# Field-attention tower: another order of work at the seam of the first two blocks of pairs, and of the first copies and transposes

### What is the reference?

```python
inner = x[:, row] * x[:, col]                      # 512 x 528 x 128, x = gathered rows
fm = relu(einsum('bpd,ad->bpa', inner, attn_W) + attn_b)
scores = einsum('ba,bpa->bp', gnn_feature, fm)
attn = softmax(scores, axis=1)
z = concatenate([gnn_feature, einsum('bp,bpd->bd', attn, inner) * 100.0], axis=1)
h = relu(concatenate([z, gnn_feature], axis=1) @ W_top1 + b_top1)
y = relu(h @ W_top2 + b_top2) @ W_top3
```

### What does the change do?

TensorE, ScalarE and VectorE each finish slot 3, the last of the first block, ahead of what they do for slot 4: `split(3)` stands ahead of `direct(4)`, `relu_y(3)` ahead of the high part and first relu of slot 4, and `low_part(3)` ahead of the product of slot 4. The fourth and fifth group are transposed and copied in slots 1 and 3, not 0 and 2. `first_copy` is parted into staging copies and the copy to the full layout; of the first three groups the staging copies go ahead of the full copies of the second and third. Each of these three groups has a PSUM bank of its own, so the third group's transpose waits for no copy, and the wait for all three copies moves from ahead of `direct(0)` into `split(0)`. `keep_busy` behind the third group runs two matmuls, not one.

```diff
-P_SLOTS = (0, 2, 6, 8, 12, 14)
+P_SLOTS = (1, 3, 6, 8, 12, 14)
...
 # VectorE, turn n
-                if n + AHEAD < ALL:
+                last_of_first = n + AHEAD == BEGIN0[1]
+                if n + AHEAD < ALL and not last_of_first:
                     product(n + AHEAD)
...
                 if n + 1 < ALL:
                     low_part(n + 1)
+                if last_of_first:
+                    product(n + AHEAD)
...
 # ScalarE, ahead of the slots (first_copy before = stage_copy + first_copy)
             for g in range(BEFORE):
                 act.wait_ge(s_xpose, g + 2)
-                first_copy(g, XBANKS + g % 2)
+                stage_copy(g, XBANKS + g)
+                if g == 0:
+                    first_copy(g, XBANKS + g)
+            for g in range(1, BEFORE):
+                first_copy(g, XBANKS + g)
...
 # ScalarE, turn n
-                if n + 1 < ALL:
+                last_of_first = n + 1 == BEGIN0[1]
+                if last_of_first:
+                    relu_y(n)
+                elif n + 1 < ALL:
                     high_part(n + 1)
                     relu_x(n + 1)
...
                     act.wait_ge(s_xpose, g + 2)
+                    stage_copy(g, AUX)
                     first_copy(g, AUX)
...
-                relu_y(n)
+                if last_of_first:
+                    high_part(n + 1)
+                    relu_x(n + 1)
+                else:
+                    relu_y(n)
...
 # TensorE, ahead of the slots
             for g in range(BEFORE):
-                if g >= 2:
-                    pe.wait_ge(s_copied, g)
-                first_transposes(g, XBANKS + g % 2)
+                first_transposes(g, XBANKS + g)
                 if g != 1:
-                    keep_busy(2 - g // 2)
+                    keep_busy(2)
             pe.wait_ge(s_split_w, 3)
-            pe.wait_ge(s_copied, 1 + BEFORE)
+            pe.wait_ge(s_copied, 1)
...
 # split(n)
                 pe.wait_ge(s_high, n + 1)
+                if n == 0:
+                    pe.wait_ge(s_copied, 1 + BEFORE)
...
 # TensorE, turn n
-                if n + 1 < ALL:
+                last_of_first = n + 1 == BEGIN0[1]
+                if last_of_first:
+                    split(n)
+                elif n + 1 < ALL:
                     direct(n + 1)
...
-                split(n)
+                if last_of_first:
+                    direct(n + 1)
+                else:
+                    split(n)
```

More of the change, by code:

```diff
@@ L619, in _, with stage_copy @@
         def _(act):
-            def first_copy(g, bank):
+            def stage_copy(g, bank):
                 f, n = GROUPS0[g]
@@ L635, in first_copy @@
                         .then_inc(s_stage, 1)
+            def first_copy(g, bank):
+                f, n = GROUPS0[g]
+                src = pp[:, bank, 0:n * TILE].rearrange("p (f b) -> p b f", b=TILE)
                 dst = AP(tensor=emb[0], offset=f, ap=[[TILE * WIDE, 128], [WIDE, TILE], [1, n]])
```

### Where does the old version spend its time?

How to read it: one execution, slowest core, us unless ns; L and a number is a source line. 1 busy time by engine, 2 the same in 40 slices (tenths; PEclk the granted TensorE clock), 3 DMA queues, 4 the chain that set the end, 5 groups by cost and what they waited for, 6 DMA issues and landing times.

```text
span 621.2 us, 12414 instructions
## 1 busy us (share of the span) xinstructions
PE 600.6 (97%) x4995; PEld 443.3 (71%) x4995; DVE 567.9 (91%) x361; ACT 520.3 (84%) x646; POOL 226.6 (36%) x143
## 2 busy tenths in 40 slices
PE   3789999999999999999999999999999999999998
PEld 2679888877776777777766777777766777765765
DVE  3599999999999999999999999999999999999943
ACT  2879999999998898888898889978898878788641
POOL 6784788847888478888000000000000000000000
PEclk9899999999999999999999999999999999999999
DMA  2113111130114423121302000010002511002200
GB/s 64 43 40 153 33 33 34 35 153 23 32 34 111 161 60 73 33 67 31 141 0 79 22 22 23 22 44 1 2 1 70 165 43 43 22 1 87 64 36 14
DMA packets 44237, 32.86 MB, mean 53 GB/s; under 512 B 22867, under 2 KB 40534, under 8 KB 43670
## 3 DMA queue, kind: packets, MB, share of 16 engines
q1 hardware_dynamic: 39382, 15.03, 9.5%
q0 software_dynamic: 4800, 17.05, 8.6%
HBM read 20.98 MB, written 11.08 MB: 52 GB/s over the span
## 4 chain that ended last, share of the span: by engine, by line
PE 70%; DVE 14%; issue 12%; ACT 2%; POOL 1%; DMA 1%; DVEq 0%; ACTq 0%
PE pp L849 30%; PE pp L834 16%; PE pp L882 14%; DVE low L476 8%; DVE prod L433 4%; PE pp L892 4%; PE pp L800 2%; PE pp L925 1%; POOL rows L382 1%; PE pp L941 1%; DVE zT L502 1%; ACT fm L697 1%; PE pp L808 1%; DVE neg_max L516 0%; ACT high L689 0%
## 5 line engine op out<-in xcount | busy, mean ns | idle before, releaser
L697 ACT ACTIVATE fm<-pp,attn_b_sb 128x512 f32<-128x512 f32 (+9 forms) x396 | 313.8, 835 | 69.5 <-PE pp L849 45.9
L433 DVE TENSOR_TENSOR prod<-emb 128x2112 f32<-128x2112 f32 (+5 forms) x140 | 302.8, 2168 | 23.0 <-ACT emb L629 9.4
L476 DVE TENSOR_TENSOR low<-prod,high 128x1536 fp32r<-128x1536 f32 (+3 forms) x132 | 220.8, 1673 | 8.7 <-ACT high L689 7.9
L398 POOL DMA_INDIRECT rows<-in_tbl_dram,ids_sb x99 | 180.8, 1826 | 51.2 <-issue 29.3
L689 ACT ACTIVATE high<-prod 128x1536 fp32r<-128x1536 f32 (+3 forms) x132 | 189.2, 1433 | 2.5 <-DVE prod L433 2.4
L849 PE MATMUL pp<-high,w_hi 128*128 128x512 f32 (+3 forms) x396 | 172.5, 436 | 0.6 <-ACT fm L697 0.6
L834 PE MATMUL pp<-prod,wT 128*128 128x288 f32 (+5 forms) x528 | 160.8, 427 | 5.8 <-DVE prod L433 4.8
L849 PE MATMUL pp<-low,w_hi 128*128 128x512 f32 (+3 forms) x396 | 151.5, 383 | 0.3 <-DVE low L476 0.3
L849 PE MATMUL pp<-high,w_lo 128*128 128x512 f32 (+3 forms) x396 | 150.8, 381 | 0.0
L882 PE MATMUL pp<-fm,diag 128*32 128x264 f32 (+4 forms) x2816 | 129.5, 329 | 1.4 <-issue 1.3
L834 PEld LDWEIGHTS pp<-prod,wT 128*128 128x128 f32 x528 | 94.0, 190 | 51.5 <-issue 25.4
(11 more groups left out here) (74 smaller groups left out, 150.6 us busy)
## 6 DMA issues: line engine op xcount, KB each, us to landing
rows_scratch<-rows POOLq DMA_DIRECT2D x4, 2048.0 KB, 7.3
yrows<-rows_scratch SPq DMA_DIRECT2D x29, 256.0 KB
rows<-in_tbl_dram,ids_sb POOLq DMA_INDIRECT x132, 3.3
square_scratch<-square SPq DMA_DIRECT2D x4, 528.0 KB, 2.7
ymat<-square_scratch SPq DMA_DIRECT2D x116, 16.0 KB
rows<-in_W_top_dram SPq DMA_DIRECT2D x1, 768.0 KB, 5.3
emb<-rows_scratch SPq DMA_DIRECT2D x1, 768.0 KB, 8.5
square_scratch<-ytmp SPq DMA_DIRECT2D x1, 512.0 KB, 3.9
```

Of the source, the lines that this page charges most:

```text
L398: pool.indirect_dma_start(out=rows[:, f, :], out_offset=None, in_=tables[f], in_offset=bass.IndirectOffsetOnAxis(ap=ids_sb[:, t, f:f + 1], ...
L433: return nc.vector.tensor_tensor(o, a, b, ALU.mult)
L476: nc.vector.tensor_tensor(low[:, s, 0:YBANKS * sh.ycols].rearrange("p (c g i) -> p c g i", c=YBANKS, g=sh.rows), split_pairs(n), high[:, s ...
L697: return nc.scalar.activation(dst, src, ACT.Relu, bias=attn_b_sb[:, 0:1])
```

### What were the times without the change?

| | before |
|---|---|
| time, median of 3 | 623.09 us |
| profiled execution: its own time / its span | 623.02 us / 621.2 us |
| mean granted TensorE clock | 0.997 of full speed |
| TensorE busy | 600.6 us (97%) |
| VectorE busy | 567.9 us (91%) |
| ScalarE busy | 520.3 us (84%) |
| GpSimd busy | 226.6 us (36%) |
| chain that ended last | TensorE 70%, VectorE 14%, issue 12%, ScalarE 2% |

### Did it help?

About level: a run takes 0.40% more time than it did.

| | before | after |
|---|---|---|
| time, median of 6 runs | 622.58 us (621.78 to 623.37) | 625.28 us (624.44 to 625.49) |
| profiled execution: its own time / its span | 623.02 / 621.2 us | 625.06 / 623.3 us |
| mean granted TensorE clock | 0.997 | 0.995 |
| TensorE, VectorE, ScalarE busy | 600.6, 567.9, 520.3 us | 602.0, 567.8, 520.3 us |

The kernel became slower: ratio 1.0040, 95% interval 1.0028 to 1.0052. Engines do the same work as before; the difference is when, and at which TensorE clock.

The account below looks back on a forecast made before the run. It took TensorE as busy without a break from about 42 us, so early shifts reach the end. At slot 6's product +1.7 - 0.95 - 0.1 gave about +0.6 us, a little perhaps lost in slack; forecast 623.5 us, range 621.0 to 625.4.

Parts of the forecast that it names:

- likeliest case: Whole kernel: no measurable change, 623.5 us; chance of staying within 0.3% put at 0.65.
- a shift at the start reaches the end unchanged: TensorE from about 42 us: busy without a break, so an early gain or loss only shifts when that stretch begins.
- the first product starts at about 16.9 us: Start, VectorE: moving back a first copy of 0.65 us lets it start at about 16.9 instead of 17.16 us.
- slot 0's split comes over a microsecond earlier: Slot 0: the fourth group's transposes leave it, so its splits and relus come over a microsecond earlier.
- the clock may hold higher at 18 to 24 us: TensorE at 18 to 24 us, clock 0.72: one more filler matmul before it may give back up to 1.2 us.
- slot 4's product comes 1.7 us late: Seam: the fifth group's copies behind slot 3's relus end near 32.0 instead of 30.2 us; product starts 1.7 us later.
- slot 4's product no longer has slot 3's low part behind it: Seam, VectorE: 0.95 us, and 0.1 us of waits, leave the way from slot 4's product to slot 6's.
- mis-sized first term: Seam: the +1.7 us for slot 4's later product, in the sum of about +0.6 us at slot 6's product.
- the strongest way to slower: Before slot 4's product: TensorE idles about 3 us, its clock falls, 1.7 us on top, 625.3 us; slower had 0.18.

### Why was the prediction right in its mechanism and wrong in its likeliest case?

A few words first: the work goes in slots. VectorE multiplies pairs of fields (the product), TensorE runs its first matmuls on the product as it is, the rest is split into a high and a low part for further matmuls, and ScalarE applies the relus. The seam is the step from slot 3 to slot 4, whose product is the first to need the fifth group of fields.

The main cause: the new order hangs the transposes and copies of the fifth group of fields behind the split and the relus of slot 3, so the product of slot 4, which reads them, starts 2.4 us late (32.69 for 30.29 us). That costs twice. VectorE's row of products is late, and TensorE idles 3.34 us, and its clock is at half for nearly 7 us (granted clock 0.81 at 30 to 36 us, 0.62 at 36 to 42, 0.50 from 34 to 40). With the clock held up by three filler matmuls (their results are read by nobody) and the product still late, the kernel took 624.08 us; with the fifth group handled ahead of slot 3's split and relus and the clock still falling in most runs, 624.03; with both, 623.21, ratio 1.0006 (0.9996 to 1.0016). So of 2.7 us lost, each part is about 1.2 us by the medians; by the ratios to before it is 0.9 us for the clock and 1.2 for the late product, each to some 0.6 us, and what is left with both taken away is not clear of noise.

The forecast was 623.5 us in a range of 621.0 to 625.4; the time was 625.28, inside the range, but a slowdown clear of noise, where no measurable change was the likeliest case. Point by point:

- That a shift at the start reaches the end unchanged, since TensorE has no break from about 42 us on: right. From slot 6's first matmuls to the reduction behind the last score it is 558.54 us before (599.32 - 40.78) and 558.50 after.
- That the first product starts at about 16.9 us: right, 16.85. That slot 0's split comes over a microsecond earlier: right, 20.61 for 22.45 us. That the clock may hold higher at 18 to 24 us: right, 1.00 for 0.72. The forecast gave this to one more filler; but with only the part ahead of the slots changed (staging copies first, one more filler), and the fourth group still in slot 0, it was 0.85, so the filler is not all of it. What the higher clock is worth had been put at up to 1.2 us. Under the new seam that whole first part is worth some 1.7 us (the new seam with the old first part took 627.02 us, in four runs from 625.43 to 629.0). Under the old seam the same first part cost 0.9 us (623.63 us). By its trace the earlier product there got in front of a gather, and the fifth group's rows came a microsecond late; this was not tried by itself, and it had not been seen coming.
- That slot 4's product comes 1.7 us late: right in kind, too small. It is 2.4: the fifth group's copies end at 32.6, not 32.0 us. By the chain that ended last they wait for slot 3's relus, which begin only at 30.26 us: ScalarE idles 1.40 us for TensorE's split of slot 3, which stands behind the scores of slots 0 and 1. Two small `diag` copies on ScalarE add 0.13 us to the chain. How the forecast got its 32.0 is not told step by step, so which of these it missed stays open.
- That slot 4's product no longer has slot 3's low part behind it, which takes 0.95 us and 0.1 of waits out of the way to slot 6's product: right to 0.01 us. From slot 4's to slot 6's product it was 6.13 us before and is 5.07 after, so slot 6's product comes 2.40 - 1.06 = 1.34 us late; with the mis-sized first term the forecast had +0.6.
- The step that failed: the clock's fall was kept out of the likeliest case and named only as the strongest way to slower, "625.3 us". It is what happened, and 625.28 us is 0.02 from it. That closeness is luck: the terms had 1.7 us on the clock and 0.6 on the late product, 2.3 on a kernel of 623.09 us; the runs give 2.7 us on one of 622.58, about 1.2 for each part. The forecast itself had TensorE idle for about 3 us at the seam, and the trace of before showed, by its clock of 0.72 at 18 to 24 us, what a thinly used TensorE is followed by.

At half clock the matmuls of slots 4 and 5 took 2.2 us longer (1.86 and 1.83 us for 1.02 each, and 2.28 for 1.73 in slot 4's split by the chains that ended last), yet holding the clock gave back about 1.2 by the medians. At full clock TensorE waits for products in that stretch (1.05 and 0.82 us with the fillers), and a halt of 1.03 us within the scores of slots 2 and 3 stands in the row, as one of 1.30 us does in the kernel before; the trace with the half clock has none.

One attempt misled at first: with the fifth group moved one slot forward, the product came early (30.47 us) and the kernel still took 624.98 us, because TensorE, in order, stood 2.78 us for the group's rows with slot 2's split behind it, and the clock fell to 0.50 behind that wait.

### What carries over to other kernels?

Finishing a slot first delays whatever the next slot's first producer needs; follow that producer's inputs through every in-order list, small copies included, before counting what is saved. If such a change leaves TensorE idle for longer, look in the trace at what its clock did behind idle or thinly used stretches, and price the fall in the likeliest case and not as a tail: here 3.34 us of idleness came with half clock, and the fall cost about 1 of 2.7 us. A wait on data placed early in an in-order list blocks everything behind it, so "earlier in the list" and "earlier in time" are different things.

### What did the runs show of the hardware?

- The clock's two levels. In two-microsecond windows of the kernel after it reads 1.00 from 14 to 32 us, 0.94 at 32 to 34 and 0.50 from 34 to 40 us; TensorE idles 3.34 us up to 34.63. The other runs have only a mean clock on record, 0.994 to 0.997 over the six, which fits such a fall in each. With the fifth group handled ahead of slot 3's split and relus TensorE idled 2.19 us in the profile, and the clock read 0.50 from 36 to 40 us; the mean clock was 0.994 to 0.997 in nine of the ten runs and 1.000 in one. The Trainium skill, "TensorE: Matmul & The Clock Gate", Part 1, says that the gate passes either half the pulses or all of them, 1.2 or 2.4 GHz; the 0.50 and 1.00 agree.
- A gather's instruction on GpSimd took 0.94 to 0.95 us when it started ahead of VectorE's first product, or with it (four traces), and 2.00 to 2.11 us when the product had started 0.06 to 0.18 us earlier (four traces). The Trainium skill, "SBUF — State Buffer", section "Who interferes with whom", states that a VectorE instruction with two SBUF inputs contends with a GpSimd instruction that reads SBUF; these durations agree with it, as the product has two such inputs and the gather takes its row numbers from a tile (`ids_sb`). With the product 0.21 us earlier (16.95 for 17.16, with only the part ahead of the slots changed) the next gathers started 1.0 to 2.1 us later.
- TensorE halted inside the scores of slots 2 and 3 for 1.30 us (before), 1.03 (with three fillers at the seam), 1.01 (with only the part ahead of the slots changed) and 0.44 us (with earlier copies of the fifth group and two fillers), all with the clock at 1.00 there, with no wait in the profile. The traces whose clock was at half just ahead show no such halt. What it is was not tried and stays open.
